# Criss-cross attention: weighing every second row in fp32 from unsplit tiles

**Profiler page.** How to read it: one execution, slowest core, us unless ns; L and a number is a source line. 1 busy time by engine, 2 the same in 40 slices (tenths; PEclk the granted TensorE clock), 3 DMA queues, 4 the chain that set the end, 5 groups by cost and what they waited for, 6 DMA issues and landing times.

```text
span 566.1 us, 12004 instructions; the slowest of 8 cores (563.3 to 566.1 us)
## 1 busy us (share of the span) xinstructions
PE 412.7 (73%) x3976; PEld 243.2 (43%) x3976; DVE 438.8 (78%) x553; ACT 327.7 (58%) x624; POOL 307.4 (54%) x245
## 2 busy tenths in 40 slices
PE   0000000299999997977677689999999999999997
PEld 0000000263454545576666545545555555455553
DVE  1787877925566674979889988888888888888884
ACT  0000000023579996947667568777787778777873
POOL 0000000015255544069899788787877788777775
PEclk9999999979999997999999999999999999999999
DMA  8999999459999509006777567777777877777762
GB/s 248 335 342 343 344 343 316 124 151 304 340 331 287 173 1 278 21 2 190 225 223 225 184 186 213 202 210 221 218 211 191 227 217 220 205 203 213 226 199 78
DMA packets 33516, 124.12 MB, mean 219 GB/s; under 512 B 3760, under 2 KB 4528, under 8 KB 27184
## 3 DMA queue, kind: packets, MB, share of 16 engines
q1 hardware_dynamic: 31824, 121.65, 70.6%
q10 hardware_dynamic: 1632, 1.70, 1.1%
HBM read 106.56 MB, written 16.78 MB: 218 GB/s over the span
## 4 chain that ended last, share of the span: by engine, by line
PE 49%; DMA 15%; DVE 14%; issue 9%; ACT 5%; SPq 5%; POOL 2%; DVEq 0%; ACTq 0%; POOLq 0%
PE banks L658 14%; PE banks L507 10%; DVE parts L947 7%; PE banks L662 7%; DMA tail<-x_chan_dram 6%; DMA region<-x_chan_dram 6%; SPq L347 5%; PE banks L622 5%; PE banks L521 4%; DMA feed<-x_rows_dram 4%; PE banks L624 3%; PE banks L623 3%; ACT tail L753 2%; DVE region L836 2%; PE banks L485 1%
## 5 line engine op out<-in xcount | busy, mean ns | idle before, releaser
L947 DVE SCALAR_TENSOR_TENSOR parts<-feed,scal,parts 128x1024 f16<-128x1024 f32 x82 | 126.1, 1542 | 4.4 <-POOL parts L441 3.8
L447 POOL TENSOR_TENSOR work<-wide,work 128x512 f16<-128x512 f32 x64 | 91.1, 1424 | 55.1 <-ACT work L818 51.9
L622 PE MATMUL banks<-work,parts 128*128 128x64 f16 (+1 forms) x680 | 80.5, 199 | 29.3 <-DVE parts L947 13.6
L658 PE MATMUL banks<-wv_high,work 128*128 128x512 f16 x256 | 97.1, 379 | 0.2 <-ACT work L818 0.2
L658 PE MATMUL banks<-wv_low,work 128*128 128x512 f16 x256 | 97.0, 379 | 0.0
L485 PE MATMUL banks<-mean_f 128*128 128x128 f32 x82 | 16.3, 369 | 107.3 <-DVE region L836 107.3
L622 PEld LDWEIGHTS banks<-work,parts 128*128 128x128 f16 x680 | 61.8, 97 | 60.7 <-issue 60.4
L433 POOL TENSOR_TENSOR resb<-resb,bias_out 128x512 f32<-128x512 f32 x64 | 82.3, 1285 | 0.0
L624 PE MATMUL banks<-work,parts 128*128 128x64 f16 (+1 forms) x680 | 80.6, 199 | 0.0
L623 PE MATMUL banks<-work,parts 128*128 128x64 f16 (+1 forms) x680 | 80.5, 199 | 0.0
L1054 DVE SCALAR_TENSOR_TENSOR wide<-banks,region 128x512 f32<-128x512 f32 x64 | 67.2, 1050 | 16.2 <-PE banks L624 14.6
(11 more groups left out here) (139 smaller groups left out, 871.4 us busy)
## 6 DMA issues: line engine op xcount, KB each, us to landing
feed<-x_cols_dram SPq DMA_DIRECT2D x64, 512.0 KB, 4.1
region<-x_chan_dram SPq DMA_DIRECT2D x29, 1024.0 KB, 26.6
tail<-x_chan_dram SPq DMA_DIRECT2D x20, 1024.0 KB, 16.4
out_dram<-resb SPq DMA_DIRECT2D x64, 256.0 KB, 4.3
feed<-x_rows_dram SPq DMA_DIRECT2D x28, 512.0 KB, 4.9
region<-x_chan_dram SPq DMA_DIRECT2D x12, 256.0 KB, 17.9
region<-x_rows_dram SPq DMA_DIRECT2D x4, 512.0 KB, 6.5
resb<-wv_dram ACTq DMA_DIRECT2D x1, 1024.0 KB, 6.6
```

The costliest lines, as they stand in the source:

```text
L447: nc.gpsimd.tensor_tensor(y_low[n % 2], y_sum[n % 2], y_high[n % 2], ALU.subtract).then_inc(y_ready, 1)
L622: pe.matmul(dst, x_high(f)[:, t, chunk], p_high[b % 2][:, cut], start=True, stop=False)
L658: pe.matmul(out_bank[n % 2], y_high[n % 2][:, k * P:(k + 1) * P], right[:, k], start=(k == 0 and right is wv_high), stop=False)
L947: nc.vector.scalar_tensor_tensor(out=low_parts_of, in0=x, scalar=alpha, in1=high, op0=ALU.mult, op1=ALU.subtract).then_inc(x_ready, 1)
```

**Old kernel.**

| | before |
|---|---|
| median of 3 runs | 584.75 us (567.87, 585.21, 584.75) |
| profiled execution | 567.64 us, span 566.1 us on the slowest core |
| cores of it | 563.3 to 566.1 us |
| busy share of the span | PE 73%, DVE 78%, ACT 58%, POOL 54% |
| row stage, first weighing to last sums | 247.66 to 320.12 us |
| busy in 282 to 298 us (16 us) | PE 11.61, DVE 14.12, ACT 10.83, POOL 14.95 us |

**Reference program.**

```python
def _criss_cross(q, k, v):
    _, _, h, w = q.shape
    e_row = jnp.einsum('bchw,bchi->bihw', q, k)
    e_col = jnp.einsum('bchw,bcjw->bjhw', q, k)
    diag = jnp.eye(h, dtype=bool)[None, :, :, None]
    e_col = jnp.where(diag, -jnp.inf, e_col)
    attn = jax.nn.softmax(jnp.concatenate([e_row, e_col], axis=1), axis=1)
    a_row, a_col = (attn[:, :w], attn[:, w:])
    return jnp.einsum('bihw,bchi->bchw', a_row, v) + jnp.einsum('bjhw,bcjw->bchw', a_col, v)

q, k, v = proj(Wq, bq), proj(Wk, bk), proj(Wv, bv)   # 1x1 convolutions, 64, 64 and 512 channels
```

**Patch.** The second row of each pair is weighed with one fp32 product for each of the four channel chunks, directly from the loaded tile and from unsplit probabilities `p_full`, which VectorE copies from PSUM, scaled by alpha. Only the first row of each pair, and its probabilities, are still split. GpSimd now makes all high parts of the row stage, ScalarE none. A load into the ring waits until both rows of the tile four places earlier are weighed (`y_done`).

```diff
+        p_full = [spare[:, b, 1].bitcast(F32) for b in range(2)]
...
-        def pool_makes_both(f):
-            return f < READY or f < ROW_PAIRS and f % 3 == 0 or f in (ROW_PAIRS, ROW_PAIRS + 1)
+        def direct(h):
+            return h % 2 == 1
...
-        def wait_parts_free(eng, f, t=1):
+        def wait_parts_free(eng, f):
 
             if f < ROW_PAIRS:
                 if f >= 3:
-                    eng.wait_ge(y_done, 2 * (f - 3) + t + 1)
+                    eng.wait_ge(y_done, 2 * (f - 3) + 1)
...
+        def split_lines(lines_of):
+            return lines_of.rearrange("p (a e n) -> p a e n", a=2, e=2)[:, :, 0]
...
             for f in range(EARLY + FEEDS, ROW_PAIRS + FEEDS):
-                sp.wait_ge(x_ready, f - FEEDS + 1)
+                sp.wait_ge(y_done, 2 * (f - FEEDS) + 2)
                 tile_load(f)
...
-                rows = slice(0 if pool_makes_both(f) else 1, 2)
+                rows = slice(0, 1 if f < ROW_PAIRS else 2)
                 nc.gpsimd.tensor_scalar(x_high(f)[:, rows], tile_at(f)[:, rows], alpha, 1.0, ALU.mult, ALU.mult
                                         ).then_inc(x_high_pool, 1)
...
                 for k in range(KC):
-                    last = weigh(row_bank[h % ROW_SUM_BANKS][:, k * P:(k + 1) * P], h // 2, h % 2, k, b,
-                                 slice(r * P, (r + 1) * P))
+                    chunk = slice(k * P, (k + 1) * P)
+                    dst = row_bank[h % ROW_SUM_BANKS][:, chunk]
+                    if direct(h):
+                        last = pe.matmul(dst, tile_at(f)[:, h % 2, chunk],
+                                         p_full[b % 2][:, r // 2 * P:(r // 2 + 1) * P], start=True, stop=True)
+                    else:
+                        last = weigh(dst, f, h % 2, k, b, slice(r * P, (r + 1) * P))
                 last.then_inc(y_done, 1)
...
-            def high_row(f):
-                wait_tile(act, f)
-                wait_parts_free(act, f, 0)
-                nc.scalar.activation(x_high(f)[:, 0], tile_at(f)[:, 0], ACT.Copy, scale=alpha
-                                     ).then_inc(x_high_act, 1)
...
-                nc.scalar.activation(p_high[b % 2], turn_bank[b % 2], ACT.Copy, scale=P_SCALE
-                                     ).then_inc(p_high_ready, 1)
+                high, turned_bank = p_high[b % 2], turn_bank[b % 2]
+                if b < ROW_BANKS:
+                    high, turned_bank = split_lines(high), split_lines(turned_bank)
+                nc.scalar.activation(high, turned_bank, ACT.Copy, scale=P_SCALE).then_inc(p_high_ready, 1)
...
-                if f + READY < ROW_PAIRS and not pool_makes_both(f + READY):
-                    high_row(f + READY)
...
-                low_parts_of, x, high = (t.rearrange("p t c -> p (t c)") for t in (x_low(f), tile_at(f), x_high(f)))
+                low_parts_of, x, high = (t[:, 0:1 if f < ROW_PAIRS else 2].rearrange("p t c -> p (t c)")
+                                         for t in (x_low(f), tile_at(f), x_high(f)))
...
-                nc.vector.scalar_tensor_tensor(out=p_low[b % 2], in0=turn_bank[b % 2], scalar=P_SCALE,
-                                               in1=p_high[b % 2], op0=ALU.mult, op1=ALU.subtract).then_inc(p_ready, 1)
+                low_part, bank, high = p_low[b % 2], turn_bank[b % 2], p_high[b % 2]
+                if b < ROW_BANKS:
+                    low_part, high = split_lines(low_part), split_lines(high)
+                    nc.vector.tensor_scalar(p_full[b % 2].rearrange("p (a n) -> p a n", a=2),
+                                            bank.rearrange("p (a e n) -> p a e n", a=2, e=2)[:, :, 1], alpha, P_SCALE,
+                                            ALU.mult, ALU.mult)
+                    bank = split_lines(bank)
+                nc.vector.scalar_tensor_tensor(out=low_part, in0=bank, scalar=P_SCALE, in1=high, op0=ALU.mult,
+                                               op1=ALU.subtract).then_inc(p_ready, 1)
```

More of the change, by code:

```diff
@@ L294, in sums_before @@
             return 2 * f if f <= ROW_PAIRS else OWN + f - ROW_PAIRS
-        def pool_makes_both(f):
-            return f < READY or f < ROW_PAIRS and f % 3 == 0 or f in (ROW_PAIRS, ROW_PAIRS + 1)
+        def direct(h):
+            return h % 2 == 1
         def act_highs(f):
-            return sum(not pool_makes_both(f2) for f2 in range(f + 1))
+            return f - ROW_PAIRS - 1
         def place_of(f):
@@ L627, in weigh_row @@
                 b, r = divmod(h, QUAD)
+                f = h // 2
                 pe.wait_ge(p_ready, b + 1)
-                pe.wait_ge(x_ready, h // 2 + 1)
+                pe.wait_ge(x_ready, f + 1)
                 if h >= ROW_SUM_BANKS:
@@ L952, in split_rows @@
                 dve.wait_ge(x_high_pool, f + 1)
-                if not pool_makes_both(f):
-                    dve.wait_ge(x_high_act, act_highs(f))
                 low(f)
```

**Predicted.** The prediction took the row stage to be bound by a ring of four tiles, a lap of 9.98 us. From 567.6 us, 4 us more for the ring and perhaps 3 back gave 569 us, 8 in 10 between 557 and 586.

**After the run.** Slower: a run takes 0.68% more time than it did.

| | before | after |
|---|---|---|
| ratio, after to before | | 1.0068, 95% interval 1.0037 to 1.0098: slower by 0.7% |
| times | 567.0 to 569.2 us | 571.5 to 572.9 us |
| profiled execution | 567.64 us | 571.89 us |
| span, mean of the 8 cores | 564.4 us | 567.9 us |
| row stage, first weighing to last sums, mean of the cores | 72.2 us | 75.7 us |

In some executions of every kernel here the granted clock of some cores stays lower the whole time; the medians over all executions (569.15 and 590.94 us) include them, while the ratios, times and stages in this text leave such executions and cores out.
Stage times are read from the first and last starts of a line's instructions on each core, the pace from the copies of the sums.

What follows compares the result with a forecast made beforehand.

Steps and rivals of the forecast that it cites:

- the ring's term: Row stage: next load waits for both rows' weighing; 0.7 us a lap, 0.17 a tile, 4 us over 24 tiles.
- TensorE's own price: Row stage: fp32 products take near 1.05 us a row, 0.38 more than now; TensorE needs 2.0 us a pair.
- What the halved splits give back elsewhere: Row stage: shorter ScalarE and VectorE queues ahead of each weighing give perhaps 3 us back.
- The sum: Whole kernel: 567.6 us, plus 4, less perhaps 3, gives 569 us, no real change; within 2%: 0.72.
- The strongest way to the other side: Row stage: VectorE's queue mainly holds the lap, so halved splits end at 555 us; faster by over 2%: 0.13.
- the two readings: Row stage: the lap is held by landing times (569 us) or mainly by VectorE's queue (555 us).

**Why the prediction missed: the ring's term was too small.**

Main cause: the second row of a pair is now read by TensorE straight from the ring, so a ring place is reloaded only after both rows are weighed. With the fp32 products kept but fed from a buffer that needs no reload, and the ring released at the low parts as before, the row stage took 60.1 us in place of 75.7, and the kernel 554.9 to 555.7 us in place of 571.5 to 572.9. So the late release costs 15.6 us of row stage, and the change without it would have won about 12 us (72.2 to 60.1).

The parts of a lap, from one load into a ring place to the next into the same place, show where this goes. They are means in us over 20 ring tiles (the ninth to the 28th) on the 8 cores, from the load issues, the landings and VectorE's timeline:

| part | before | changed | changed, released at the low parts |
|---|---|---|---|
| load, issue to landing | 4.7 | 4.6 | 5.1 |
| landing to start of the low part: high part and waits | 2.6 | 1.2 | 1.5 |
| low part on VectorE | 1.9 | 1.1 | 1.1 |
| end of the low part to the next load | 0.1 | 3.2 | 0.1 |
| lap | 9.3 | 10.1 | 7.8 |

- **TensorE's own price: nearly right.** Forecast were 1.05 us for an fp32 row and 2.0 us for a pair with its turns; measured were 0.95 and 1.80 (mean over the first eight pairs of the changed kernel). It does not bound the ring tiles, which take 2.55 us each.
- **The ring's term: the step that failed.** Forecast were 0.7 us a lap, 0.17 us a tile, 4 us over 24 tiles. Measured were 2.55 us a tile after 2.29, so 0.26 a tile, 6.2 us. Both sides of the forecast sum were too small. It let the lap gain 1.7 us, the weighing of a pair; the table has 3.1. The forecast left out that TensorE weighs in order and may begin a batch only after two passes of VectorE over its probabilities: for every second tile these passes, 0.82 us, come first, for the others the weighing of the tile ahead, and hand-overs come on top. Moving the two passes ahead of the low part brought the stage from 75.7 to 71.0 us. On the other side the forecast let the lap lose 0.9 us on VectorE and 0.1 on GpSimd; the table has 0.7 on the low part, near the forecast, and 1.4 between landing and low part, where GpSimd has less to do (in 282 to 298 us it was busy 14.95 us before and 9.04 after). That hides part of the miss.
- **What the halved splits give back elsewhere: right in size, without a working.** Forecast were "perhaps 3 us". The first eight tiles, which need no ring place to come free, went from 2.23 to 1.80 us a pair: 3.0 us over seven intervals. As the forecast named neither these tiles nor a sum, the match is in part luck.
- **The start of the column stage: left out.** The loads of the first four column tiles also wait for weighings now; the time from the last row sums to the first value projection grew from 4.5 to 5.3 us. That the one causes the other is likely, but no run separates it.
- **The sum.** Forecast: 567.6 + 4 - 3, rounded to 569, and called no real change. Measured: +6.2 on the ring tiles, -3.0 on the first eight, +0.8 at the start of the columns, and small remainders, together +3.5 us on the cores' mean span. That 569 lies near the measured 571.9 is in part luck, as a release priced too low stood against savings priced too low.
- **The strongest way to the other side: half true.** It said that if VectorE's queue and not the landings held the lap, halved splits would bring 555 us. They do so when the place is released early. The kernel before already pointed there: its first eight pairs, which wait for no ring place, took 2.23 us each, nearly the 2.29 of the ring tiles, and GpSimd was busy 14.95 of 16 us. The prediction took one lap of 9.98 us, longer than the mean of 9.3, for the pace of the kernel before, and weighed the two readings as rivals; in fact the change removes the limit of the splitting engines and makes the ring the limit.

A fifth ring place, put into memory that the change had made idle, took the stage to 64.9 us and the kernel to 558.89 us, 0.9859 of the time before (0.9831 to 0.9888). So the same arithmetic is a gain of 1.4% once the ring is deep enough for the longer hold.

Dips of TensorE's clock are not needed for the slowdown: core 5 of the changed kernel had a full granted clock over 250 to 300 us and still took 2.53 us a ring tile.

What stays open: in the changed kernel the low part of every second tile takes 1.45 us in place of 0.75, because a GpSimd instruction that starts just before holds VectorE off. Moving that instruction by one tile brought the stage to 73.5 us, yet clearly on four of the eight cores only, and no run shows why not on the others. This run and the one with the passes moved ahead rest on one time each.

**What to carry to other kernels.**

When a second engine starts to read a buffer directly, the place is held until that engine is done. Add up the new lap, from release over landing and every pass in the in-order queues on the way to the next release, and divide it by the number of places before counting any engine's saving. An engine's saving is worth something only where it shortens that lap, and a place more, or a pass moved out of the lap, can be worth more than the cheaper arithmetic. A releaser in a profile may be just the end of a queue: here TensorE waited for VectorE's probabilities, which stood behind low parts, which stood behind GpSimd, which stood behind a load.

**What the runs showed of the hardware.**

**VectorE and GpSimd hold each other off.** The low part of one row has two forms in the changed kernel: about 0.75 us (81 of the 170 in 258 to 312 us on the 8 cores) and about 1.45 us (87), with almost nothing between. The timeline of both engines on core 4, VectorE first (start us, us, what):

```profile
276.14 0.75 DVE L954 SCALAR_TENSOR_TENSOR wide<-feed,scal,wide 128x512 f16<-128x512 f32 x1 [1.19 <-POOL wide L447]
280.18 1.45 DVE L954 SCALAR_TENSOR_TENSOR parts<-feed,scal,parts 128x512 f16<-128x512 f32 x1 [3.28 <-POOL parts L447]
```

```profile
275.35 0.69 POOL L447 TENSOR_SCALAR wide<-feed,scal 128x512 f16<-128x512 f32 x1 [1.67 <-DMA feed<-x_rows_dram]
279.38 0.69 POOL L447 TENSOR_SCALAR parts<-feed,scal 128x512 f16<-128x512 f32 x1 [3.34 <-DMA feed<-x_rows_dram]
280.04 1.04 POOL L430 TENSOR_TENSOR region<-region,lines 128x512 f32<-128x512 f32 x1
281.06 1.13 POOL L447 TENSOR_SCALAR parts<-feed,scal 128x512 f16<-128x512 f32 x1
```

At 276.14 GpSimd is idle: 0.75 us. At 280.18 GpSimd's scaling of a batch of probabilities (L430) had begun 0.14 us earlier: 1.45 us, and GpSimd's next instruction, 0.69 us when alone, takes 1.13. With the scaling moved by one tile, the low parts that had taken 1.45 us took 0.75 (90 of 96), and most of the others took 1.45 (85 of 96). The Trainium skill, "SBUF — State Buffer", section "SBUF: two separate sides", calls the pair of ports that the two engines share "an exclusive lock, not a bandwidth split": of a VectorE instruction with two SBUF inputs and a GpSimd instruction that reads SBUF, the one that starts first holds it for its whole length. The trace agrees in kind: the delay was 0.70 us, where GpSimd's instruction had 0.90 left to run. In the kernel before, with low parts of twice the size, the scaling of a batch took 1.67 us on average, and 1.05 in the changed kernel; that the lock is the reason there too is likely, but no run separates it.

**TensorE's clock fell in one idle spell and not in another as long.** Stretches of the changed kernel, core 4 (stretch, its length, busy us and number of records of PE, PEld, DVE, ACT and POOL, granted clock, DMA share, GB/s):

```profile
261.00:265.00 4.00, 0.74 (x7) 0.51 (x6) 2.47 (x4) 1.30 (x2) 2.80 (x3) 0.85 0.81 243
265.00:268.00 3.00, 2.94 (x20) 2.97 (x21) 2.34 (x4) 0.00 (x0) 2.89 (x3) 0.50 0.22 85
268.00:271.00 3.00, 3.00 (x23) 2.94 (x23) 0.91 (x2) 1.02 (x1) 0.06 (x1) 0.57 0.51 162
```

TensorE was busy 0.74 of 4 us, standing idle for 3.32 us before 265.06, and then worked at a granted clock of 0.50, the lower level (1.2 GHz): f16 products came 0.107 us apart in place of 0.056, and an fp32 row took 1.81 us in place of 0.95, so that two pairs lost about 2.6 us. After a later idle spell of 3.35 us (before 282.71) the granted clock was 1.00, the upper level.

**An fp32 product costs 4.3 f16 ones.** A row's four fp32 products took 0.95 us, 0.237 each, against 0.0557 for an f16 product of the same size. The Trainium skill, "FP8 and Floating Point Precision", section "TensorE Precision Notes", puts true fp32 at four passes through the array. The trace agrees roughly, with a ratio of 4.3. Against the three f16 passes of the split, fp32 is thus 1.4 times as dear on TensorE.
